# Differential attention layer on eight cores: value products eight steps behind, second head's weight loads spread, tail normalisation on ScalarE with statistics on GpSimd, FFN two tiles behind

**Trace summary.** The page is one execution under the profiler, slowest core; times in us unless marked ns, Lnnn a source line. Parts: engine busy times, 40 slices in busy tenths (PEclk is TensorE's granted clock), DMA queues, the critical chain, the costliest instruction groups (busy, mean ns, idle before and its releaser), DMA issues.

```text
span 2362.0 us, 32670 instructions; the slowest of 8 cores (2318.0 to 2362.0 us)
## 1 busy us (share of the span) xinstructions
PE 2250.7 (95%) x10240; PEld 1007.8 (43%) x10240; DVE 1450.4 (61%) x2243; ACT 1247.7 (53%) x2274; POOL 119.1 (5%) x201
## 2 busy tenths in 40 slices
PE   6979999999999999999999999999997899999994
PEld 2434444444444444444444444444442344444442
DVE  1346566666656666666666666656664567777776
ACT  0346666666666666666666666666665611111111
POOL 3100000000000000000000000000010110000000
PEclk9989999999999999999999999999997789999997
DMA  9986757667777767676767676666698973343332
GB/s 144 128 110 117 121 103 129 104 121 119 116 118 115 116 111 122 109 122 116 116 107 126 105 122 117 106 113 92 121 179 136 182 177 106 106 106 107 106 90 80
DMA packets 689127, 280.02 MB, mean 119 GB/s; under 512 B 657344, under 2 KB 668096, under 8 KB 686400
## 3 DMA queue, kind: packets, MB, share of 16 engines
q1 hardware_dynamic: 654192, 164.81, 42.6%
q0 software_dynamic: 34768, 113.13, 24.3%
HBM read 156.77 MB, written 33.03 MB: 80 GB/s over the span
## 4 chain that ended last, share of the span: by engine, by line
PE 74%; DMA 10%; DVE 10%; issue 3%; ACT 1%; POOL 1%; DVEq 0%; ACTq 0%; POOLq 0%; SPq 0%
PE psP L321 43%; PE psS L340 18%; PE psO L352 9%; DMA xr<-x 3%; DMA dt<-p 3%; DMA out<-xr 3%; DVE tf L755 2%; DVE xr L760 2%; DVE f L758 2%; PE psS L307 1%; PE psP L378 1%; DMA wr<-wqkv 1%; DVE xr L767 1%; ACT dump L646 1%; DVE xr L722 1%
## 5 line engine op out<-in xcount | busy, mean ns | idle before, releaser
L433 ACT ACTIVATE p<-psS 128x1024 bf16<-128x1024 f32 x1024 | 1048.5, 1024 | 625.2 <-PE psS L340 603.5
L321 PE MATMUL psP<-xw,wr 128*128 128x512 bf16 x4800 | 1194.1, 379 | 0.5 <-DVE qk L447 0.5
L321 PEld LDWEIGHTS psP<-xw,wr 128*128 128x128 bf16 x4800 | 469.9, 98 | 568.5 <-issue 3.4
L340 PE MATMUL psS<-qk 128*128 128x512 bf16 x2048 | 617.1, 383 | 16.7 <-ACT p L433 16.5
L463 DVE SCALAR_TENSOR_TENSOR p<-p,gg 128x2048 bf16<-128x2048 bf16 x256 | 602.1, 2352 | 27.4 <-DVE p L461 1.0
L340 PEld LDWEIGHTS psS<-qk 128*128 128x128 bf16 x2048 | 201.3, 99 | 265.7 <-issue 37.9
L352 PE MATMUL psO<-dt,vv 128*128 128x512 bf16 x1024 | 268.8, 386 | 23.5 <-DMA dt<-p 23.5
L454 DVE TENSOR_TENSOR ss<-acc 128x2 f32<-128x2 f32 x256 | 40.5, 158 | 407.1 <-ACT p L433 407.0
L447 DVE CAST qk<-psP 128x512 bf16<-128x512 f32 x245 | 168.3, 687 | 186.6 <-PE psP L321 185.7
L646 ACT ACTIVATE dump<-xr 128x1024 bf16<-128x1024 f32 x64 | 67.6, 1057 | 310.1 <-DVE xr L760 308.6
L433 ACT ACTIVATION_READ_ACCUMULATOR p<-psS 128x1 f32 x1024 | 199.2, 195 | 0.0
(11 more groups left out here) (70 smaller groups left out, 772.7 us busy)
## 6 DMA issues: line engine op xcount, KB each, us to landing
wr<-wqkv POOLq DMA_DIRECT2D x75, 512.0 KB, 6.2
xr<-x POOLq DMA_DIRECT2D x16, 1024.0 KB, 6.5
out<-xr POOLq DMA_DIRECT2D x16, 1024.0 KB, 5.1
xw<-xT POOLq DMA_DIRECT2D x16, 512.0 KB, 12.8
wob<-wo POOLq DMA_DIRECT2D x16, 512.0 KB, 9.1
xw<-wob POOLq DMA_DIRECT2D x16, 512.0 KB, 6.3
wf<-wffn POOLq DMA_DIRECT2D x16, 512.0 KB, 6.6
osc<-ot SPq DMA_DIRECT2D x60, 128.0 KB, 2.8
```

What stands on the lines that cost most here:

```text
L321: mm = te.matmul(psP[:, (g % 2) * 512:(g % 2) * 512 + 512], wr[:, (i % WSLOTS) * 2048 + c * 128:(i % WSLOTS) * 2048 + (c + 1) * 128], xw[: ...
L340: mm = te.matmul(psS[k % 2][:, n * 512:(n + 1) * 512], q, qk[h % 2][:, k0:k0 + 512], start=True, stop=True)
L433: sc.activation(out, psS[k % 2][:], AF.Exp, scale=INV_SQRT_HD, accum_out=acc[:, (s % 4) * 4 + j:(s % 4) * 4 + j + 1]).then_inc(sEXP, 1)
```

**Timings so far.**

| | before |
|---|---|
| time, median of 3 runs | 2360.53 us |
| the profiled execution's own time | 2363.63 us |
| its span, slowest core (core 7) | 2362.0 us |
| spans of the eight cores | 2318.0 to 2362.0 us |
| TensorE busy | 2250.7 us, 95% |
| VectorE busy | 1450.4 us, 61% |
| ScalarE busy | 1247.7 us, 53% |
| GpSimd busy | 119.1 us, 5% |
| mean granted TensorE clock, cores 0 to 7 | 0.987 0.985 0.988 0.989 0.983 0.987 0.976 0.974 |

**Task.**

```python
# x: (8, 2048, 2048); 16 heads of 128; weight int8 (2048, 2048)
q1, k1, q2, k2, v = (heads(x @ w.T) for w in (q1_w, k1_w, q2_w, k2_w, v_w))
attn1 = softmax(q1 @ k1.T / sqrt(128)); attn2 = softmax(q2 @ k2.T / sqrt(128))
out = (attn1 - lam * attn2) @ v
x = layernorm(x + merge_heads(out) @ o_w.T)
# FFN: per-token int8 quantisation
scale = max(absmax(x), 1e-7) / 127;  q = round(x / scale)
y = float16((q @ weight.T) * scale * w_scale + bias)
x = layernorm(x + y)          # no gain and no bias in either layernorm
```

**Patch.** There are six edits. PVLAG goes from 6 to 8, so that the last two value blocks (instead of one) are left behind the last step; the fill units of the last head are spread in other numbers over its steps. The weight loads 7 to 20 wait for a later projection group than the one that frees their slot, and the copies of the output weights start later. The projection weights lie in DRAM in contiguous pieces. In the tail, both layernorms' multiply and add go from VectorE to ScalarE (two halves of 128x1024 each), and the small arithmetic of mean and inverse deviation goes from VectorE and ScalarE's square root to twelve GpSimd operations with a power. Loads and stores of `xr` go from GpSimd's queue to SyncE's, and the output is stored in halves. From the third tile on, the output projection of tile i+3 stands where that of tile i+4 stood, behind the FFN of tile i, and the quantisation runs two tiles ahead.

```diff
-PVLAG = 6
+PVLAG = 8
-FILL = (8, 8, 0, 8, 12, 12, 0, 12, 12, 12, 3, 12, 12, 12, 3, 12)
+FILL = (0, 8, 8, 8, 3, 12, 12, 12, 3, 8, 12, 12, 3, 12, 12, 12)
...
                 for i in range(WSLOTS, H * NM):
                     old = i - WSLOTS
-                    g.wait_ge(sPJ, group_at(old // NM, NB - 1, old % NM) + 1)
+                    freed = group_at(old // NM, NB - 1, old % NM) + 1
+                    g.wait_ge(sPJ, max(freed, GPH + 2 * old) if old < 2 * WSLOTS else freed)
                     ...
                     wload(i)
-                    if i % 4 == 0 and i // 4 - 2 < NC_:
-                        g.dma_start(out=wob_d[i // 4 - 2], in_=wo_d[i // 4 - 2]).then_inc(sWC, 16)
+                    if i % 4 == 0 and i >= 16:
+                        g.dma_start(out=wob_d[i // 4 - 4], in_=wo_d[i // 4 - 4]).then_inc(sWC, 16)
...
                 def vstep(h):
-                    return (group_at(h, NB - 1, 0) - GPH * h + 1) * NC_ // 20
+                    return max((group_at(h, NB - 1, 0) - GPH * h + 1) * NC_ // 20, PVLAG - 3)
...
+                for kt in range(NT):
+                    pv(NB * H - 2, kt)
                 for u in range(FREST, FMID):
                     fill(u)
...
# GpSimd, tail
+            def moments(n, scol, col):
+                g.wait_ge(sSQ, 2 * n)
+                m, e = mv[:, 0:1], mv[:, 1:2]
+                var, r0, t = (lv[:, col + j:col + j + 1] for j in range(3))
+                r, nb = lv[:, col + 4:col + 5], lv[:, col + 5:col + 6]
+                tick(g.tensor_tensor(mv[:, 2:4], st[:, scol:scol + 2], st[:, scol + 2:scol + 4], OP.add))
+                tick(g.tensor_scalar(mv[:, 0:2], mv[:, 2:4], INV_D, None, OP.mult))
+                tick(g.tensor_tensor(t, m, m, OP.mult))
+                tick(g.tensor_tensor(t, e, t, OP.subtract))
+                tick(g.tensor_scalar(var, t, LN_EPS, None, OP.add))
+                tick(g.tensor_tensor(r0, var, lv[:, 15:16], OP.pow))
+                tick(g.tensor_tensor(t, r0, r0, OP.mult))
+                tick(g.tensor_tensor(t, t, var, OP.mult))
+                tick(g.tensor_scalar(t, t, -0.5, 1.5, OP.mult, OP.add))
+                tick(g.tensor_tensor(r, r0, t, OP.mult))
+                tick(g.tensor_tensor(t, m, r, OP.mult))
+                g.tensor_scalar(nb, t, -1.0, None, OP.mult).then_inc(sRN, 1)
...
             for i in range(NT):
-                g.wait_ge(sOR, i + 1)
-                g.dma_start(out=out_d[i * 128:(i + 1) * 128, :], in_=xr[i % 4][:]).then_inc(sOS[i % 4], 16)
-                if i + 4 < NT:
-                    g.wait_ge(sOS[i % 4], 16 * (i // 4 + 1))
-                    xload(i + 4)
+                moments(last_moment(i), 8 + 4 * (i % 2), 8)
+                if i == 0:
+                    first(4)
+                if 2 <= i < NT - 3:
+                    first(i + 3)
...
# SyncE, tail
+            def store(i):
+                for half in range(2):
+                    sy.wait_ge(sNL, 2 * i + half + 1)
+                    sy.dma_start(out=out_d[i * 128:(i + 1) * 128, half * 1024:(half + 1) * 1024],
+                                 in_=xr[i % 4][:, half * 1024:(half + 1) * 1024]).then_inc(sOS[i % 4], 16)
...
# TensorE, tail
             for i in range(NT):
                 ffn(i)
-                if i + NPRE + 1 < NT:
-                    outproj(i + NPRE + 1)
+                if i == 0:
+                    outproj(NPRE + 1)
+                if i >= 2 and i + NPRE < NT:
+                    outproj(i + NPRE)
...
# ScalarE, tail
-            def root(n, col):
-                sc.wait_ge(sVAR, n)
-                sc.activation(lv[:, col + 1:col + 2], lv[:, col:col + 1], AF.Sqrt).then_inc(sSD, 1)
+            def normalise(i, n, col, sem):
+                sc.wait_ge(sRN, n)
+                for half in range(2):
+                    y = xr[i % 4][:, half * 1024:(half + 1) * 1024]
+                    sc.activation(y, y, AF.Identity, scale=lv[:, col + 4:col + 5],
+                                  bias=lv[:, col + 5:col + 6]).then_inc(sem, 1)
...
# VectorE, tail: moments() and finish() go, and of quantise()
-                r, nb = moments(first_moment(i), first_col(i), 0)
-                tick(ve.tensor_scalar(y, y, r, nb, OP.mult, OP.add))
-                fence()
+                ve.wait_ge(sNF, 2 * i + 2)
...
             for i in range(NT):
+                if i == NT - 3:
+                    quantise(NT - 1)
                 add_ffn(i, 0)
                 add_ffn(i, 1)
-                finish(i)
-                if i + NPRE < NT:
-                    quantise(i + NPRE)
-                if i + NPRE + 1 < NT:
-                    add_x(i + NPRE + 1, 0)
-                    add_x(i + NPRE + 1, 1)
+                if i < 2:
+                    quantise(i + 3)
+                if 3 <= i < NT - 3:
+                    quantise(i + 2)
+                if i == 0:
+                    add_x(4, 0)
+                    add_x(4, 1)
+                if 2 <= i < NT - 3:
+                    add_x(i + 3, 0)
+                    add_x(i + 3, 1)
```

More of the change, by code:

```diff
@@ L71, in first_moment @@
 def first_moment(i):
-    return i + 1 if i < NPRE else 2 * i - 1
+    if i <= NPRE:
+        return i + 1
+    return 6 if i == NPRE + 1 else 2 * i - 1
 def first_col(i):
@@ L81, in last_moment @@
 def last_moment(i):
-    return min(2 * i + NPRE + 1, i + NT + 1)
+    if i < 2:
+        return 5 + 2 * i
+    return min(2 * i + 4, i + NT + 1)
 def fill_span(qt):
@@ L98, in build_program @@
     x_d = nc.dram_tensor("x", [NT, 4, 128, 512], F32, kind="ExternalInput").ap()
-    w_d = nc.dram_tensor("wqkv", [H * NM, 128, NC_ * 128], F32, kind="ExternalInput").ap()
+    w_d = nc.dram_tensor("wqkv", [H * NM, NPC, 128, PCH * 128], F32, kind="ExternalInput").ap()
     wo_d = nc.dram_tensor("wo", [NC_, 4, 128, 512], F32, kind="ExternalInput").ap()
@@ L131, in build_program @@
         sXI = sems("sXI0", "sXI1", "sXI2", "sXI3")
+        sXJ = sems("sXJ0", "sXJ1", "sXJ2", "sXJ3")
         sOS = sems("sOS0", "sOS1", "sOS2", "sOS3")
         sTQ = sems("sTQ0", "sTQ1")
-        sA, sF, sZ, sSQ, sVAR, sSD, sQ, sZ2, sVC, sOR, sFE = sems(
-            "sA", "sF", "sZ", "sSQ", "sVAR", "sSD", "sQ", "sZ2", "sVC", "sOR", "sFE")
+        sA, sF, sZ, sSQ, sQ, sZ2, sVC, sNF, sNL, sRN, sGC, sFE = sems(
+            "sA", "sF", "sZ", "sSQ", "sQ", "sZ2", "sVC", "sNF", "sNL", "sRN", "sGC", "sFE")
         scale_all = E(nc.sbuf_tensor("scale_all", [128, NT], F32))
@@ L213, in wload @@
                 def wload(i):
-                    g.dma_start(out=wr[:, (i % WSLOTS) * 2048:(i % WSLOTS + 1) * 2048],
-                                in_=w_d[i]).then_inc(sW[i % WSLOTS], 16)
+                    g.dma_start(
+                        out=wr[:, (i % WSLOTS) * 2048:(i % WSLOTS + 1) * 2048].rearrange("p (q t) -> p q t", q=NPC),
+                        in_=w_d[i].rearrange("q p t -> p q t")).then_inc(sW[i % WSLOTS], 16)
                 def xpiece(tb, p):
@@ L224, in wpiece @@
                     g.dma_start(out=wr[:, i * 2048 + p * w:i * 2048 + (p + 1) * w],
-                                in_=w_d[i][:, p * w:(p + 1) * w]).then_inc(sX[0][p], 16)
+                                in_=w_d[i, p]).then_inc(sX[0][p], 16)
                 for n in range(NB * NPC):
@@ L538, in _, with tick, first @@
                 wfload(c)
+            gn = [0]
+            def tick(inst):
+                gn[0] += 1
+                inst.then_inc(sGC, 1)
+                g.wait_ge(sGC, gn[0])
+            def moments(n, scol, col):
[15 more added lines that the diff above has]
+                g.tensor_scalar(nb, t, -1.0, None, OP.mult).then_inc(sRN, 1)
+            def first(i):
+                if 1 <= i < NPRE:
+                    g.wait_ge(sPX, 4 * i + 4)
+                    tick(g.tensor_tensor(st[:, 4:8:2], stp[:, 4 * i:4 * i + 2], stp[:, 4 * i + 2:4 * i + 4], OP.add))
+                moments(first_moment(i), first_col(i), 0)
+            tick(g.memset(lv[:, 15:16], -0.5))
+            first(0)
             for j in range(4):
@@ L542, in _ @@
                 wfload(c)
[L543 to L546, removed]
+            first(1)
+            first(2)
+            first(3)
             for i in range(NT):
-                g.wait_ge(sOR, i + 1)
-                g.dma_start(out=out_d[i * 128:(i + 1) * 128, :], in_=xr[i % 4][:]).then_inc(sOS[i % 4], 16)
-                if i + 4 < NT:
-                    g.wait_ge(sOS[i % 4], 16 * (i // 4 + 1))
-                    xload(i + 4)
-            for r in range(4):
-                g.wait_ge(sOS[r], 16 * NT // 4)
+                moments(last_moment(i), 8 + 4 * (i % 2), 8)
[3 more added lines that the diff above has]
+                    first(i + 3)
         @blk.sync
@@ L570, in qtrans @@
                 sy.wait_ge(sQ, 2 * (i + 1))
-                if i == 0:
-                    sy.wait_ge(sPV, NB * H)
                 if i >= 2:
@@ L576, in qtrans, with xload @@
```

(60 more changed lines are left out.)

**Predicted.** TensorE was taken to bound the kernel, 95% of the slowest core's span; terms of 18 + 15 + 10 + 15 = 58 us took 2360.5 to 2302 us. The prediction was 2303 us, range 2280 to 2332 us.

**Outcome.** Change in run time: -2.3%.

| | before | after |
|---|---|---|
| time, median | 2359.44 us | 2303.82 us |
| ratio, with its 95% interval | | 0.9767 [0.9745, 0.9789] |
| the profiled execution's own time | 2363.63 us | 2301.2 us |
| its span, slowest core | 2362.0 us (core 7) | 2299.7 us (core 0) |
| spans of the eight cores | 2318.0 to 2362.0 us | 2282.1 to 2299.7 us |

What follows compares the result with a forecast made beforehand.

Steps and rivals of the forecast that it cites:

- The sum: Whole kernel: gains of 18 + 15 + 10 + 15 = 58 us, taking 2360.5 us to 2302 us.
- The stop near 120 us: Core 7, TensorE stood 16.3 us behind an exponential's turning DMA; spreading weights should win 16 us plus 2 us of slow clock.
- 15 us in the last head: Value blocks waited 23.5 us for turned tiles; two more steps of lag should win 15 us.
- part of the wait would come back on ScalarE: Last head: turned tiles also free the exponential's buffer four steps on, so some of the 23.5 us returns as ScalarE wait.
- Moving normalisation off VectorE and giving the x load a tile more: Tail, TensorE idle about 5 us in 100, 11.5 us waiting for the add of x; should return about 10 us.
- The second half of the predicted sentence: Tail: giving the x load a tile more, named with moving normalisation off VectorE for about 10 us together.
- The drain: Behind the last FFN product: lighter VectorE work following closely should shrink 31 us to some 16 us, winning 15 us.
- The strongest way to a slower kernel: Tail: GpSimd's 24 small operations per tile at over 1 us each, TensorE losing 6 us more in 13 tiles, about 2365 us.
- The clock of 0.80 in the last head: Last head: TensorE's clock of 0.80 was said not to be touched by the change.

**Why the prediction was right, and where it was right for another reason.**

**The sum held, 2303 against 2303.82 us.** Two halves made it. For a mean core 24.4 of the 47.8 us came before the tail and 23.4 in the tail and behind it. The main cause in the attention part is the lag of eight (with its numbers of fill units) together with the contiguous weight pieces, and that the copies no longer delay a turning DMA in the first steps; in the tail it is the new order, with the x loads and stores on SyncE's queue. With the lag of six and its fill numbers put back the kernel took 2325.74 us; with only the weight rows put back it took 2309.66 to 2328.91 us; with only the order of the tail put back it took 2398.55 us; with the order kept and all normalisation back on VectorE it took 2305.44 us. That the sum came within 1 us is in part luck. Its terms, 18, 15, 10 and 15 us, were read on the slowest core; on a mean core the four stretches they belong to gave 12.6, 10.4, 12.9 and 10.5 us. The slowest core gained more than the mean, because the spread between the cores fell from 44 to 18 us.

**The stop near 120 us was to go by spreading the weights, 18 us.** It went, on all cores, but not by that edit alone: with the spread undone the kernel took 2299.96 to 2308.64 us and no core stopped. The step that failed is the attribution. Before, a 512 KB DRAM-to-DRAM copy of output weights ran among the weight loads there (on core 1 a copy and three loads were issued between 91.6 and 94.2 us), and a turning DMA took up to 31 us to land. The kernel before with just these copies moved to later loads was about 18 us faster (ratio 0.9922), and the longest turning there fell to 12 us on core 1. That the copy delays the turning is shown by this; how it does is not. In the kernel after, the early copies are harmless (2297.31 to 2303.91 us with them), so the spread or the pieces are a second remedy; which of the two was not tried. The size of the term was judged on core 7, which had 16.3 us of it; the mean of the eight cores is 9 us, and it counted nearly in full because the time is the slowest core's.

**The lag was to win 15 us in the last head.** It did in size and not in kind. The last head with its two moved value blocks ran 10.4 us shorter for a mean core, 13.9 us when the block that moved into it is counted. The prediction said that part of the wait would come back on ScalarE, since a turned tile also frees the buffer of the exponential four steps later. That is what the profile shows. Waits of ScalarE in the last head, in the kernel before (core 7) and after (core 0):

```profile
ACT p L433 <- DMA dt<-p: 2.6, 1, 2.6
```

```profile
ACT p L442 <- DMA dt<-p: 25.7, 6, 9.7
```

Over the eight cores it is at most 2.6 us before and 9.2 to 25.7 us after. What the prediction lacked is that by the lag alone all of the wait comes back, and that the lag has a partner. TensorE's waits in the last head, mean of eight cores in us:

| kernel | for turned tiles in the value product | for an exponential | last head |
|---|---|---|---|
| before | 22.0 | 0.5 | 127.5 |
| before, with the lag alone | 3.0 | 28.0 | 131.6 |
| after, with the lag of six | 23.8 | 0.6 | 126.1 |
| after, with the old weight rows | 2.1 | 26.4 | 131.3 |
| after | 3.0 | 15.3 | 117.1 |

The lag turns some 19 us of one wait into 26 us or more of the other with the old rows, and into 15 us with the pieces. Alone in the kernel before the lag won nothing (2362 and 2373 us, against 2352 to 2370 us on the same chip). Of the 13.9 us only some 4 are waits for turned tiles, direct or through an exponential; 4 more are waits of the fill units for VectorE's add (4.6 us on six cores before, none after), and for the rest TensorE did its work at a higher granted clock, 0.89 to 0.95 in the last head against 0.78 to 0.92. In six kernels with both the lag and the pieces, among them one with the old tail, the mean last head was 115.5 to 120.0 us; in five kernels that lacked one of them, 126.1 to 131.6. How the weight rows act on a stretch in which no weights are loaded is not shown. The queue of the turning DMAs shows where the two part. Timelines of core 1, between 18 and 8 us ahead of its last head, first with the pieces, then with the old rows (start, us, queue):

```profile
1725.59 1.21 POOL L508 DMA_DIRECT2D oc<-osc  x1 [33.72 <-DMA osc<-ot]
1726.79 3.01 POOL L499 DMA_DIRECT2D xw<-wob  x4
...
1735.49 3.72 SPq L266 DMA_TRANSPOSE vv<-vt  x1
```

```profile
1731.99 1.21 POOL L507 DMA_DIRECT2D oc<-osc  x1 [35.99 <-issue]
...
1733.19 3.02 POOL L498 DMA_DIRECT2D xw<-wob  x4
1737.64 8.57 SPq L265 DMA_TRANSPOSE vv<-vt  x1
```

With the pieces the loads of attention output and output weights are issued 9.9 and 8.7 us ahead of the turning of the last head's values, with the old rows only 5.7 and 4.5 us ahead, and that turning then holds the queue 8.57 us instead of 3.72. It is so on all eight cores: 3.7 to 6.0 us with the pieces, 8.6 to 10.3 us with the old rows. The following turnings start late, and TensorE waits 27.0 us for exponentials in that kernel on core 1, against 9.7 us. That is an order of events, and only argued as a cause.

**Moving normalisation off VectorE and giving the x load a tile more was to win 10 us in the tail.** The tail's products took 407.2 us instead of 420.1 for a mean core, 12.9 us, but not all of it is the tail's: with the whole old tail behind the new attention part they took 414.7 us. The tail's own edits won the other 7.5 us, which is close to what TensorE waited for the add of x in the kernel before (6.3 to 11.5 us on the eight cores, 7.9 in the mean). Of the 5.4 us left, about 2.5 are the lower clock that cores 6 and 7 had in the profiled execution of before; the rest was not traced further. The second half of the predicted sentence is the cause, the first is not. Before, VectorE waited 31.5 us in the tail (core 7) for x that had to be loaded into the slot of the tile just stored, and that add was needed in the same round. With the order alone, all arithmetic on its old engines, the products of the tail took 408.1 us. With the engines alone and the old order they took 498.9 us, because the round then ran through VectorE, ScalarE, GpSimd, ScalarE and back, and VectorE waited 219.5 us for normalised tiles. Both kept the x loads and stores on SyncE's queue, so what the queue does by itself is open.

**The drain was to shrink from 31 to 16 us.** It shrank to 20.1. The step that was mis-sized is the last tile's chain, and a term was missing that won 4 us. The order alone, all arithmetic on its old engines but the output stored in halves from SyncE's queue, gave 25.3 us. VectorE's part of the 5.3 us won is 1.2 us: its last normalisation ended 22.2 us behind the last product before, and 20.9 us there (core 2, product ended at 2273.16 us):

```profile
2292.76 1.34 DVE L797 TENSOR_SCALAR xr<-xr,lv 128x2048 f32<-128x2048 f32 x1
```

The store behind it took the span to its end 8.4 us later before, and 4.3 us later there (2298.4 us). The prediction named the store but gave it no share of the gain; whether the halves or the queue shortened it was not tried. The engines gave the other 5.2 us. The missing 4 us stand in the timeline of the kernel after, around and behind its last product (core 0; start, us, engine):

```profile
2277.62 1.23 DVE L804 SCALAR_TENSOR_TENSOR xr<-f,xr 128x1024 f32<-128x1024 f16 x1
2277.73 1.20 POOL L562 TENSOR_SCALAR mv<-mv 128x2 f32<-128x2 f32 x1 [0.16 <-POOL mv L561]
...
2279.08 0.20 POOL L563 TENSOR_TENSOR lv<-mv 128x1 f32<-128x1 f32 x1
...
2279.64 1.28 DVE L799 SCALAR_TENSOR_TENSOR tf<-psO,scale_all,wsb_sb 128x1024 f32<-128x1024 f32 x1 [0.78 <-PE psO L684]
2279.77 0.22 POOL L565 TENSOR_SCALAR lv<-lv 128x1 f32<-128x1 f32 x1 [0.16 <-POOL lv L564]
...
2281.03 1.23 DVE L802 TENSOR_TENSOR f<-tf,bb_sb 128x1024 f16<-128x1024 f32 x1
2281.19 1.12 POOL L568 TENSOR_TENSOR lv<-lv 128x1 f32<-128x1 f32 x1
...
2284.80 2.38 ACT L715 ACTIVATE xr<-xr,lv 128x1024 f32<-128x1024 f32 x2 [7.79 <-POOL lv L572]
2287.08 1.04 ACT L707 ACTIVATE dump<-xr 128x1024 bf16<-128x1024 f32 x1
```

GpSimd's twelve operations take 4.5 us for the last tile, where VectorE is idle (2289.60 to 2294.05 us; VectorE and ScalarE took 2.8 us for this arithmetic in the kernel before), and 7.5 us for the tile before it (2277.16 to 2284.70 us), where three of them, of about 0.2 us elsewhere, took 1.1 to 1.2 us beside an add on VectorE. ScalarE takes its work in order, so the squares of the last tile, whose sum was ready at 2283.6 us, waited behind the normalisation of the tile before and began at 2287.08 us. In the steady tail these waits cost nothing; the whole move of work to ScalarE and GpSimd changed the time by less than the runs can tell (0.9749 [0.9726, 0.9771] without it, 0.9767 [0.9745, 0.9789] with it).

**The strongest way to a slower kernel was GpSimd at over 1 us for each operation, 2365 us.** The figure does not follow from its own terms: 6 us in each of 13 tiles are 78 us, and on top of the 2302 us of the sum that is 2380 us. GpSimd's operations took 0.2 us, the power 0.57 us, and a round 4.5 to 7.5 us, in a tail that gives each tile 27.6 us. The danger was real with the old order only, where the kernel took 2398.55 us.

**The clock of 0.80 in the last head was to stay.** It did not show in the profiled execution of the kernel after, where no core had less than 0.89 over its last head. But a pair of cores had 0.978 over the whole span in two of three executions of the kernel after with the old weight rows, and these cores then ended last, at 2323 to 2327 us against 2310 us without it. It comes and goes between executions of one kernel. Such a pair, at 0.970 to 0.978, was seen only in kernels with the old rows (the kernel before and this one), and in none of 21 undisturbed executions of six kernels with the pieces, which had 0.986 or more on every core; the kernel with the old order of the tail is not counted, since its gaps bring all cores to 0.973 to 0.979. Whether the rows have a part in it was not tested.

**What to carry to other kernels.**

When the time is that of the slowest core, split the span of all cores at the same marks: here the stretch that is equal on all of them (1651.5 us) had no waits to win any more, and the ones that vary hold the waits for DMAs. In a software pipeline ask first which round a reused slot is needed in, and only then which engine does the arithmetic; a slot reloaded and used in the same round cost the whole chain here, whoever computed. When a wait is hidden, look for where it comes back: the lag alone moved it from the value product to the exponential. An edit that gains nothing alone can gain with another, so undo each in the final kernel as well as adding it to the first.

**What the runs showed of the hardware that was not expected.**

- GpSimd's small operations wait for VectorE beside some of its instructions only. A GpSimd operation on 128x1 took 0.19 to 0.23 us beside a VectorE operation that reads PSUM and one SBUF tensor (L799), and 1.12 to 1.20 us beside one that reads two SBUF tensors (L802, L804), up to the end of that operation, whose 1.23 us did not change. The Trainium skill, page "SBUF — State Buffer", section "SBUF: two separate sides", says that when VectorE has two SBUF inputs and GpSimd reads SBUF, whichever starts first holds a shared pair of ports for its whole instruction and the other is blocked; the trace agrees, with VectorE first.
- A turning DMA that lands in 4.4 to 4.5 us in the median of the steady steps (600 to 1600 us) took up to 31.9 us beside a burst of weight loads with a DRAM-to-DRAM copy among them, and up to 39.9 us in the kernel before with the lag of eight, which has the same burst.
- Issuing a weight load on GpSimd took 751 ns with the contiguous pieces and 534 ns with the long rows, and it landed in 7.0 instead of 6.2 us; the layout did not pay in the load itself.
